# Last stage of a decoder block: state formed on VectorE alone, finished tile copied by ScalarE, low parts from SBUF, products in a new order

**Profiler page.** The page is one execution under the profiler, slowest core; times in us unless marked ns, Lnnn a source line. Parts: engine busy times, 40 slices in busy tenths (PEclk is TensorE's granted clock), DMA queues, the critical chain, the costliest instruction groups (busy, mean ns, idle before and its releaser), DMA issues.

```text
span 917.9 us, 15520 instructions
## 1 busy us (share of the span) xinstructions
PE 815.6 (89%) x5786; PEld 425.3 (46%) x5786; DVE 652.8 (71%) x1390; ACT 435.3 (47%) x860; POOL 320.9 (35%) x305
## 2 busy tenths in 40 slices
PE   4899999999999998899976689876689999999997
PEld 3674442333333333466654222235555656656643
DVE  7875668888988875677785667425378778778772
ACT  5466427777777775043342556533324424424410
POOL 2000007777777777010000334343223423423310
PEclk9999999999999999999987675656699999999999
DMA  8676432231313221202228131110001011011011
GB/s 330 235 240 219 145 100 72 68 106 53 114 59 101 85 88 42 104 10 75 61 82 301 44 100 43 48 44 18 1 1 37 12 47 46 0 46 35 1 35 58
DMA packets 75772, 75.81 MB, mean 83 GB/s; under 512 B 37509, under 2 KB 63893, under 8 KB 75062
## 3 DMA queue, kind: packets, MB, share of 16 engines
q1 hardware_dynamic: 75142, 68.77, 24.1%
q10 hardware_dynamic: 560, 6.12, 1.8%
HBM read 53.56 MB, written 21.04 MB: 81 GB/s over the span
## 4 chain that ended last, share of the span: by engine, by line
PE 64%; DVE 15%; ACT 6%; issue 5%; SPq 4%; POOL 3%; DMA 2%; DVEq 0%; ACTq 0%; POOLq 0%; PEldq 0%
PE psum L1706 8%; PE psum L2073 6%; PE psum L1792 5%; PE psum L1843 5%; DVE m_neg L1323 4%; PE psum L2034 4%; PE psum L1900 4%; PE psum L1907 3%; PE psum L1832 3%; PE psum L1853 3%; PE psum L2000 3%; PE psum L2095 3%; SPq L555 2%; PE psum L1978 2%; PE psum L2077 2%
## 5 line engine op out<-in xcount | busy, mean ns | idle before, releaser
L1323 DVE TENSOR_REDUCE m_neg<-psum 128x1 f32<-128x512 f32 x256 | 165.4, 681 | 26.3 <-PE psum L1792 24.3
L948 ACT ACTIVATE region_x<-psum 128x512 f32<-128x512 f32 x256 | 142.8, 597 | 55.9 <-PE psum L1832 54.5
L700 POOL TENSOR_TENSOR region_p<-region_x 128x2048 f32<-128x2048 f32 x32 | 145.2, 4538 | 38.0 <-ACT region_x L948 24.9
L1792 PE MATMUL psum<-ops 96*128 96x512 f16 x256 | 96.4, 384 | 5.5 <-DVE m_neg L1323 5.1
L1832 PE MATMUL psum<-ops 98*128 98x512 f16 x256 | 95.5, 381 | 0.9 <-ACT region_x L948 0.8
L1706 PE MATMUL psum<-region_x,region_w 128*128 128x512 f16 x320 | 71.9, 379 | 1.2 <-ACT region_x L858 1.2
L1843 PE MATMUL psum<-region_x,v_g 128*32 128x512 f32 x512 | 67.8, 604 | 0.0
L1792 PEld LDWEIGHTS psum<-ops 96*128 96x128 f16 x256 | 24.7, 97 | 87.4 <-DVE m_neg L1323 70.0
L1900 PE MATMUL psum<-sign_o_all,region_a 128*128 128x512 f16 x256 | 60.0, 386 | 3.9 <-DVE region_p L1406 2.8
L1088 ACT ACTIVATE region_p<-psum 128x512 f32<-128x512 f32 (+2 forms) x96 | 39.4, 462 | 41.4 <-PE psum L1989 40.9
L2073 PE MATMUL psum<-region_a,c_o 128*128 128x512 f16 x256 | 58.4, 381 | 0.0
(11 more groups left out here) (256 smaller groups left out, 1620.4 us busy)
## 6 DMA issues: line engine op xcount, KB each, us to landing
ops<-q_scr SPq DMA_DIRECT2D x48, 128.0 KB, 2.6
region_a<-in_x SPq DMA_DIRECT2D x8, 512.0 KB, 8.9
region_a<-in_w_q SPq DMA_DIRECT2D x8, 512.0 KB, 8.0
region_w<-in_kern SPq DMA_DIRECT2D x16, 256.0 KB, 2.8
kern_scr<-region_w SPq DMA_DIRECT2D x32, 128.0 KB, 1.9
region_p<-in_x SPq DMA_DIRECT2D x8, 512.0 KB, 3.6
region_a<-kern_scr ACTq DMA_DIRECT2D x1, 4096.0 KB
out<-region_w SPq DMA_DIRECT2D x7, 512.0 KB, 2.6
```

The lines of the kernel that those rows point to most:

```text
L700: pool.tensor_tensor(pair_sum[:, n], prob_a[:, 2 * n], prob_a[:, 2 * n + 1], ALU.add).then_inc(pair_ready, 1)
L948: act.activation(prob_a[:, kt, j, :], psum[:, (0, 4, 5)[(16 * i + n) % 3], :], ACT.Exp, scale=A_SCALE).then_inc(p_ready, 1)
L1323: dve.tensor_reduce(m_neg[:, i % 3, n:n + 1], psum[:, 1 + (16 * i + n) % 3, :], AX_X, ALU.max, negate=True).then_inc(s_max, 1)
L1792: pe.matmul(psum[:, 1 + (16 * i + n) % 3, :], qa_op[u][0:A_MAX, j, qt * P:(qt + 1) * P], k_op[u][0:A_MAX, :], start=True, stop=True).then_ ...
```

**Old kernel.**

| | us |
|---|---|
| median of 3 runs | 918.22 (915.11 to 923.42) |
| the profiled execution | 919.7 |
| its span in the profile | 917.9 |

**Task.**

```python
# rat_write: y -> new state (called twice, k = 1 and 2)
o_d, A_B = y @ wod_w.T, y @ wab_w.T + wab_b
delta = softplus(o_d[..., H:] @ du_w.T + du_b)       # 256 wide
A_neg = -softplus(A_logit)
A_bar = exp(delta * A_neg)                           # 3 x 256
B_bar = (A_bar - 1.0) / (A_neg - SSM_EPS) * B_proj
h_new = concat([hs[..., :3] * A_bar + out * B_bar, hs[..., 3:] + out * delta * B_skip])
...
# between the two: read, normalise, gate with the context
mlp_in = rat_read(h_mid, ...)
mlp_out = silu(mlp_in[..., :H] @ ctx.T) * (mlp_in[..., H:] @ ctx.T)    # 1024 wide
...
x = x + h_out
f = layernorm(x)
x = x + f @ kernel + bias + (f @ A_eff.T) @ B_eff.T  # adapters: 64 rows in all
```

**Modification.** The write's formula is rewritten: with W = r x out, VectorE forms (h + W) * A - W in four passes, the first two of which don't need A; POOL no longer multiplies the state. ScalarE copies the finished tile out of PSUM, and VectorE adds the residual in SBUF. ScalarE also copies the whole turned dense input to SBUF (fT), and VectorE forms fT_lo from that, behind the new state. Scaling the dense input (to_dense) is parted from the statistics before it (add_state) and stands in the next round, behind the next write's beginning. On TensorE the next tile's first-write products move to the end of the round, the turn of the dense input comes after four of the second write's sixteen products, and the dense products lie elsewhere between the other steps. The adapters' inner product moves from PSUM bank 5 to bank 1.

```diff
+        wr = Write(region_w[:, 3 * H:3 * H + N_Z], region_w[:, 3 * H + N_Z:3 * H + 2 * N_Z], abar, bbar)
+        wr_0 = Write(yn[:, 0:N_Z], yn[:, N_Z:2 * N_Z], mlpT_f, out_t)
-        h2T = ops[:, 4 * S:8 * S].bitcast(F32).rearrange("p (c n) -> p c n", c=KC)
+        h2T, fT = (ops[:, n * S:(n + 4) * S].bitcast(F32).rearrange("p (c n) -> p c n", c=KC) for n in (4, 8))
...
@@ -306,7 +307,7 @@
             with eng.Fori(0, (NT - 4) // 2) as it:
                 for u in (1, 0):
                     round_(it * 2 + 4 - u, u, True, True, True, True)
-            round_(NT - 1, 1, True, True, True, True)
+            round_(NT - 1, 1, True, True, True, LAST)
             round_(NT, 0, False, True, True, True)
             round_(NT + 1, 1, False, False, True, True)
...
-            def write(k, i, h, b=wr):
-                h3 = h.rearrange("p (s r c) -> p s r c", s=HS, r=RH)
-                a3 = b.abar[:, 0:3 * H].rearrange("p (s r c) -> p s r c", s=HS, r=RH)
-                write_a(k, i, a3)
-                write_h(k, i, h3, a3, b)
-
             def write_a(k, i, a3):
                 pool.wait_ge(W["sp_ready"][k], i + 1)
                 pool.tensor_tensor(a3, sp_b[:, 0:H].rearrange("p (s r) -> p s r", s=HS).unsqueeze(3).broadcast_to([P, HS, RH, C - 1]),
                                    sp_b[:, H:].rearrange("p (r c) -> p r c", r=RH).unsqueeze(1).broadcast_to([P, HS, RH, C - 1]),
                                    ALU.mult).then_inc(W["da_ready"][k], 1)
-            def write_h(k, i, h3, a3, b):
-                pool.wait_ge(W["abar_ready"][k], i + 1)
-                pool.tensor_tensor(b.h_a.rearrange("p (s r c) -> p s r c", s=HS, r=RH), h3[:, :, :, 0:C - 1], a3,
-                                   ALU.mult).then_inc(W["ha_ready"][k], 1)
...
-            write(0, 1, h_in)
+            write_a(0, 1, a3)
             attended(2)
             read_root_2(1)
             read_lo(1)
-            write(1, 0, h_0)
+            write_a(1, 0, a3)
             dense_root(0)
             for i in range(2, NT + 1):
                 if i < NT:
-                    write(0, i, h_in)
+                    write_a(0, i, a3)
                     if i + 1 < NT:
                         attended(i + 1)
                     read_root_2(i)
-                h3 = h_mid[(i - 1) % 2].rearrange("p (s r c) -> p s r c", s=HS, r=RH)
-                a3 = wr.abar[:, 0:3 * H].rearrange("p (s r c) -> p s r c", s=HS, r=RH)
                 write_a(1, i - 1, a3)
                 if i < NT:
                     read_lo(i)
-                write_h(1, i - 1, h3, a3, wr)
                 dense_root(i - 1)
...
                 act.activation(mlpT_f.rearrange("p (h n) -> p h n", h=2), psum[:, bank:bank + 2, :], ACT.Tanh, scale=0.5 / F_GAIN).then_inc(tanh_ready, 1)
                 act.preload_act_table_set("natural_log_exp_and_others")
+            def copy_out(i):
+                act.wait_ge(f_mm, i + 2)
+                act.wait_ge(out_stored, 16 * i + 16)
+                act.activation(out_t.rearrange("p (h n) -> p h n", h=2), psum[:, 4:6, :], ACT.Copy, scale=1.0 / F_GAIN).then_inc(out_copied, 1)
+
             def round_(i, u, first, second, dense, done):
                 if first:
                     low_first(i)
                     log_part(0, i)
-                if second:
-                    low_second(i - 1)
+                if done:
+                    copy_out(i - 3)
+                if first:
+                    decays(0, i)
                 if dense:
                     act.wait_ge(fT_mm, i - 1)
                     turned(fT_hi, 6, fT_ready)
+                    if done:
+                        act.wait_ge(fT_lo_ready, i - 2)
+                    act.activation(fT.rearrange("p (h c) n -> p h (c n)", h=2), psum[:, 6:8, :], ACT.Copy).then_inc(fT_ready, 1)
                 if second:
+                    low_second(i - 1)
                     low_turned(i - 1)
                 if first:
-                    decays(0, i)
+                    act.wait_ge(h2T_mm, i + 1)
+                    turned(h2T, 6, h2T_ready)
+                if second:
+                    log_part(1, i - 1)
                 if second and not first:
-                    log_part(1, i - 1)
                     decays(1, i - 1)
                 if dense:
                     act.wait_ge(axT_mm, i - 1)
-                    act.activation(axT[0:R2, :], psum[0:R2, 5, 0:P], ACT.Copy).then_inc(axT_ready, 1)
-                if first:
-                    act.wait_ge(h2T_mm, i + 1)
-                    turned(h2T, 6, h2T_ready)
-                if second and first:
-                    log_part(1, i - 1)
+                    act.activation(axT[0:R2, :], psum[0:R2, 1, P:2 * P], ACT.Copy).then_inc(axT_ready, 1)
                 if first:
                     read_turned(i, y2_hi, ynT)
                 if second and first:
...
                 dve.tensor_tensor(bs2, sp_b[:, 0:H].rearrange("p (s r) -> p s r", s=HS),
                                   ab_b[:, N_A:].unsqueeze(1).broadcast_to([P, HS, RH]), ALU.mult).then_inc(w["b_step"], 1)
-                dve.wait_ge(w["b_step"], 4 * i + 1)
+                dve.wait_ge(w["b_step"], 5 * i + 1)
                 dve.tensor_tensor(bs2, bs2, o2, ALU.mult).then_inc(w["b_step"], 1)
-                dve.wait_ge(w["b_step"], 4 * i + 2)
+                dve.wait_ge(w["b_step"], 5 * i + 2)
                 dve.tensor_tensor(to4[:, :, :, C - 1], h4[:, :, :, C - 1], bs2, ALU.add).then_inc(w["hn_ready"], 1)
-
-                if dense:
-                    dense_lo(i - 2)
+                dve.wait_ge(w["r_step"], 3 * i + 3)
+                dve.tensor_tensor(w3, r_b.rearrange("p (r c) -> p r c", r=RH).unsqueeze(1).broadcast_to([P] + mid),
+                                  o2.unsqueeze(3).broadcast_to([P] + mid), ALU.mult).then_inc(w["b_step"], 1)
+                dve.wait_ge(w["b_step"], 5 * i + 3)
+                dve.tensor_tensor(to4[:, :, :, 0:C - 1], h4[:, :, :, 0:C - 1], w3, ALU.add).then_inc(w["b_step"], 1)
+                dve.wait_ge(w["b_step"], 5 * i + 4)
                 dve.wait_ge(w["abar_ready"], i + 1)
-                dve.wait_ge(w["r_step"], 3 * i + 3)
-                dve.scalar_tensor_tensor(b.bbar[:, 0:3 * H].rearrange("p (s n) -> p s n", s=HS), b.abar[:, 0:3 * H].rearrange("p (s n) -> p s n", s=HS),
-                                         -1.0, r_b.unsqueeze(1).broadcast_to([P, HS, N_A]), ALU.add, ALU.mult).then_inc(w["b_step"], 1)
-                dve.wait_ge(w["b_step"], 4 * i + 3)
-                dve.tensor_tensor(bb3, bb3, o2.unsqueeze(3).broadcast_to([P] + mid), ALU.mult).then_inc(w["b_step"], 1)
-                dve.wait_ge(w["b_step"], 4 * i + 4)
-                dve.wait_ge(w["ha_ready"], i + 1)
-                dve.tensor_tensor(to4[:, :, :, 0:C - 1], b.h_a.rearrange("p (s r c) -> p s r c", s=HS, r=RH), bb3, ALU.add).then_inc(w["hn_ready"], 1)
+                dve.tensor_tensor(to4[:, :, :, 0:C - 1], to4[:, :, :, 0:C - 1], a3, ALU.mult).then_inc(w["b_step"], 1)
+                dve.wait_ge(w["b_step"], 5 * i + 5)
+                dve.tensor_tensor(to4[:, :, :, 0:C - 1], to4[:, :, :, 0:C - 1], w3, ALU.subtract).then_inc(w["hn_ready"], 1)
...
@@ -1588,17 +1581,8 @@
             write_end(0, 0, h_0, h_0, b=wr_0)
             def dense_lo(i):
-                dve.wait_ge(fT_ready, 2 * i + 2)
-                for h in range(2):
-                    dve.tensor_tensor(fT_lo[:, 4 * h:4 * h + 4, :], psum[:, 6 + h, :].rearrange("p (c n) -> p c n", c=4),
-                                      fT_hi[:, 4 * h:4 * h + 4, :], ALU.subtract).then_inc(fT_lo_ready, 1)
-
-            def to_mid(i, u, dense, done):
-                to_state(i, h_in)
-                write_begin(0, i)
-                if done:
-                    finish(i - 3)
-                write_end(0, i, h_in, h_mid[u], dense)
+                dve.wait_ge(fT_ready, 3 * i + 3)
+                dve.tensor_tensor(fT_lo, fT, fT_hi, ALU.subtract).then_inc(fT_lo_ready, 1)
             def read_2(i):
...
+
+            def to_dense(i):
                 dve.wait_ge(f_rstd, i + 1)
-                dve.tensor_scalar(h_out, x1_t, mv[:, 0, 0:1], rstd[:, 0, 0:1], ALU.subtract, ALU.mult).then_inc(xf_ready, 1)
-
+                dve.tensor_scalar(h_out, x1[:, ds(i, 1), :].rearrange("p o n -> p (o n)"), mv[:, 0, 0:1], rstd[:, 0, 0:1],
+                                  ALU.subtract, ALU.mult).then_inc(xf_ready, 1)
             def finish(i):
-                dve.wait_ge(f_mm, i + 2)
-                dve.wait_ge(out_stored, 16 * i + 16)
-                dve.scalar_tensor_tensor(out_t.rearrange("p (h n) -> p h n", h=2), psum[:, 4:6, :], 1.0 / F_GAIN,
-                                         x1[:, ds(i, 1), :].rearrange("p o (h n) -> p (o h) n", h=2), ALU.mult, ALU.add).then_inc(out_ready, 1)
+                dve.wait_ge(out_copied, i + 2)
+                dve.tensor_tensor(out_t, out_t, x1[:, ds(i, 1), :].rearrange("p o n -> p (o n)"), ALU.add).then_inc(out_ready, 1)
```

(148 more changed lines are left out.)

**Predicted.** TensorE was taken to bound the last stage: 1.7 us in each of five rounds (8.5 us), about 0.5 us in the first full round and 1.5 us draining, 10 us cut to 9.5 us, giving 908.7 us, range 901 to 917.

**Effect.** The edit saved 1.0% of the run time.

| | before | changed |
|---|---|---|
| median, in the pair of series after the prediction | 918.71 us (4 runs) | 907.88 us (905.04 to 910.45, 4 runs) |
| ratio, interval | | 0.9897 (0.9849 to 0.9945) |
| median, timed again beside the experiments | 917.3 us (13 runs) | 908.1 us (905.99 to 913.35, 4 runs) |
| ratio, interval | | 0.9899 (0.9812 to 0.9985) |
| the profiled execution, its span | 919.7, 917.9 us | 907.08, 905.4 us |

What follows compares the result with a forecast made beforehand.

Steps and rivals of the forecast that it cites:

- its two waits for ScalarE: Last stage, steady round: TensorE waits 1.2 us for the copied turned dense input and 0.5 us for the normalised read.
- The term was 1.7 us a round: Last stage: gain claimed in each of five steady rounds, 8.5 us in sum.
- VectorE, at some 28 us of a 32 us round, stays off the path: Last stage: VectorE rises from 26.46 to some 28 us of a 32.4 us round without bounding it.
- the fourth pass costs 0.6 us a write: VectorE's state write: four passes of 0.95 us against 1.26 + 0.95 + 0.96 us, so 0.6 us more.
- VectorE's waits for POOL and ScalarE: Last stage: VectorE's waits for POOL and ScalarE, 0.8 and 0.7 us, go, with POOL's 2.27 us product.
- the turn's early place costs no wait for the dense input: TensorE, before the dense input's turn: some 9 us of work cover VectorE's about 8 us, wait taken as nothing.
- the 9 us it counted up to the turn: TensorE's work from last gate product to turn: low parts, both first-write groups, adapters and four products, some 9 us.
- The first full round and the end: Last stage: about 0.5 us gained in the first full round, 1.5 us in the draining ones.
- a write on the path gains 1.3 us: Stage's start and once at its end: POOL's 2.27 us and a 0.96 us pass become two 0.96 us passes.
- its cut to a gain of 9.5: Whole kernel: the 10 us summed gain lowered to 9.5 us for new handshakes.
- The forecast's strongest case against it: TensorE stops each round for dense input or adapters' load, about 2 us over the gain in six rounds: 925 us.

**Why the prediction was right.**

The forecast was 908.7 us, the median is 907.88 us. That the two are within 1 us is luck, since the runs of one kernel lie 5 us apart and more. The main cause of the gain is that TensorE lost all of its idle time in the steady rounds, 34.04 us down to 32.04 us, 10.0 us over five of them. It took two things at once, and either one undone alone costs over half of that gain: the order on TensorE (with the turn of the dense input put back behind all second-write products, the round is 33.29 us, with the 1.2 us wait for ScalarE's copy back, and the kernel takes 918.0 us) and a shorter way on VectorE to the new state (with the low parts put back ahead of the state, and TensorE's order kept, it is 33.20 us, with 1.0 us of waiting for the state).

- That TensorE bounds the stage, and that its two waits for ScalarE (1.2 and 0.5 us a round) are what there is to win: right. The term was 1.7 us a round and measured 2.0: all idle time went, 1.87 us, and the busy time shrank from 32.20 to 31.99 us too.
- That VectorE, at some 28 us of a 32 us round, stays off the path: the step that was wrong, though it cost the forecast little. Its busy time was near the forecast (28.7 to 29.2 us in four rounds, 27.8 us in the last). But what counts is when the state is ready, and that had 0.3 us of room before and has 0.04 to 0.23 us after, and none in one round, which took 32.28 us. The way from the gated product to the state is 2.4 to 2.9 us shorter (15.6 us before, 12.7 to 13.1 us now), since finishing the old tile, the low parts and the next input now stand behind it. The prediction didn't name this as a term at all. How much each of the three is worth wasn't tried, except for the low parts. In the kernel before, with three moves in the lists that took away both waits for ScalarE, the round was still 33.80 us, a wait of 0.8 us for the second write's low part (made by those moves) and one for the state having taken their place.
- That the fourth pass costs 0.6 us a write and VectorE's waits for POOL and ScalarE (0.7 and 0.8 us a round, named the other way round) go: the waits went, but the price was too low. The four passes take 4.20 us in the mean, the three took 3.17 us: 1.0 us more. The 1.26 us that the prediction took as the price of one of the old passes were 0.96 us and a wait for POOL inside the pass, and one of the new passes meets a POOL pass in every second write. The worth was wrong too. The prediction had it off the path in a steady round. Done alone in the kernel before it made a round 0.7 us longer (ratio 1.0043, 1.0006 to 1.0081). In the changed kernel it is the other way: with POOL's product put back, the round takes 32.81 us in place of 32.04 and the kernel 912.68 us in place of 908. Its worth depends on what stands ahead of the state.
- That the turn's early place costs no wait for the dense input: right in the steady rounds, where there is none and the 9 us it counted up to the turn were 9.0 us, wrong in the first full round. There TensorE waits 1.5 us for the dense input and 1.5 us for the state, which it didn't before, and 1.8 us for the gated product (1.5 us before). In the end it waits 2.6 us for the dense input, where it was 2.1 us before.
- The first full round and the end were put at 0.5 and 1.5 us of gain. They are 1.9 us of loss together (1.3 us gained, 3.2 us lost). 3.0 us more of the low products now stand behind the gate products (3.67 us in place of 0.65), so they are pushed from round to round and done at the end, when there are no first-write products any more to share the time with; the first round is lighter by them and waits instead. TensorE's busy time says the same: 3.4 us less in the first full round, 4.0 us more in the end.
- That a write on the path gains 1.3 us, at the start and once at the end: borne out once. In the second write of tile 0, which is on the chain that ended last, the gated product behind it starts 2.4 us after the decay (ScalarE's exponential) in place of 3.6 us, 1.2 us gained. The state itself is there 1.6 us sooner after it, but now two ScalarE passes end last. In the kernel before, the chain doesn't run through the first write of tile 0, and it doesn't run through the last write either: in the end it runs through the adapters' load, in both kernels.

So the total was right by mis-sized terms that offset each other: 10.0 us in place of 8.5 in the steady rounds, and -1.9 in place of +2 at the ends, 8.1 us in all. The forecast's own terms add up to 10.5 us, not to the 10 us it gives, before its cut to a gain of 9.5. What the profiled pair has beyond 8.1 us lies ahead of the first full round, where the clock differs between the traces: the stretch of 0.7 us less (33.33 to 32.62 us) took 34.27 us when the changed kernel was profiled again.

The forecast's strongest case against it, that TensorE stops each round for the dense input or for the adapters' load, didn't happen in a steady round. Its 925 us isn't what its terms give: 2 us lost in each of six rounds come to 930 us.

**What to carry to other kernels.**

An engine with 20% of idle time may still be the next bound: measure the room of each hand-over (state ready, state used) and take off what a hand-over takes when the user waits for it; the busy share doesn't tell. A pass that takes longer than its kind does alone may hold a wait that no wait column shows. When two engines work in one ring, a reordering on one pays only as far as the other's hand-over moves too, so look in the other's list for what stands ahead of the hand-over and isn't needed for it. What is pushed behind in every round is done at the end without cover, and that is a term of the sum.

**What the runs showed of the hardware.**

TensorE's clock fell where its waits grew a little, and that cost more than the waits. In the first full round of the changed kernel with the low parts ahead, TensorE was busy 1.81 us of 4; then it had 0.50 of its clock, the 1.2 GHz level, for over 8 us. In the changed kernel the same place had 2.76 us of 4, and the clock stayed at 2.4 GHz. First the former, then the latter (the granted clock is the number behind POOL's):

```profile
673.00:677.00 4.00, 1.81 (x10) 1.16 (x10) 2.73 (x4) 0.71 (x2) 0.00 (x0) 0.93 0.02 4
677.00:681.00 4.00, 4.00 (x18) 3.50 (x18) 1.15 (x4) 1.29 (x3) 0.00 (x0) 0.50 0.00 0
681.00:685.00 4.00, 4.00 (x18) 2.06 (x18) 2.53 (x8) 0.27 (x1) 0.70 (x1) 0.50 0.00 0
```

```profile
676.00:680.00 4.00, 2.76 (x17) 1.80 (x17) 3.85 (x8) 1.08 (x2) 0.00 (x0) 1.00 0.02 4
680.00:684.00 4.00, 4.00 (x32) 2.78 (x31) 1.75 (x7) 1.18 (x3) 0.70 (x1) 1.00 0.00 0
```

The round took 40.55 us in place of 34.98, with 5.6 us more although the wait itself had grown by 1.0 us (2.5 in place of 1.5). With the turn late it was the same, 39.51 us. The Trainium skill, "TensorE: Matmul & The Clock Gate", Part 1, says that a gate sets the clock by how busy the engine has been recently. The traces agree so far that both falls came at such a place, the other one behind 4 us of which 2.15 were busy. But the changed kernel was busy 2.22 of 4 us from 660 to 664 us and kept its clock, so the busy share of 4 us alone doesn't tell the cases apart. What does wasn't tried.

A VectorE pass over 768 columns with both inputs in SBUF took 0.96 us alone, and longer when it began while POOL was at work. Both of the changed kernel, VectorE first:

```profile
754.15 1.66 DVE L1564 TENSOR_TENSOR region_p<-region_p,region_w 128x768 f32<-128x768 f32 x1 [0.18 <-ACT region_w L1052]
```

```profile
753.40 1.59 POOL L814 TENSOR_TENSOR lo_st<-ynT,hi_st 128x512 f16<-128x512 f32 x1 [2.78 <-ACT ynT L1094]
```

POOL's pass ends at 754.99 us, VectorE's at 755.81 us, 0.82 us later. It is the same each time: in the last stage of the eight traces 76 such passes began while a POOL pass ran. They took 1.22 to 2.45 us, and every one ended 0.81 to 0.82 us after POOL's did. So such a pass waits until POOL has ended, and its wait is counted as busy. The other way round POOL gives way: passes that began before POOL's took 0.95 to 0.96 us, and POOL's became longer, the one above 1.59 us where it had taken 1.16 us in the kernel before. The form of the pass made no difference: the old formula's first pass (SCALAR_TENSOR_TENSOR) took 1.24 to 1.29 us in the steady rounds of the kernel before, each time with POOL at work at its start, and 0.96 us where it began first. The Trainium skill, "GPSIMD Engine Reference", section 1 (Specifications), has the two engines share their interfaces to SBUF, with contention for VectorE instructions of two SBUF inputs; the traces agree. Passes of the kernel before with one input in PSUM kept their 0.95 us beside a POOL product of 2.45 us.
